# A transformer layer on 8 cores: loads of x, V and Q/K weights tied to later modulation steps, diagonals made on ScalarE

### What is the reference?

```python
mod = (silu(c) @ wmod).reshape(8, 6, 1, 1024)
sa, ca, ga, sb, cb, gb = (mod[:, i] for i in range(6))   # ga, gb then clamped away from zero
h = layernorm(x) * (1 + ca) + sa                         # x is 8 x 2048 x 1024, f32
x = x + ga * attention(h)                                # causal, 16 heads of 64, W_Q, W_K, W_V, W_O
h = layernorm(x) * (1 + cb) + sb
x = x + gb * moe(h)                                      # shared expert + top 1 of 8 experts, SwiGLU
```

### Which lines change?

The V weights, which were let go after modulation step 8 and counted by one semaphore, are let go after step 12, with a semaphore for each of four parts that TensorE waits for one by one. x tiles 0 and 1 are loaded after step 8 (before: tiles 0 to 3 after step 6, 4 to 6 behind the first row), tiles 2 to 6 after the last diagonal. The diagonals are made by ScalarE and no longer by VectorE. The statistics and normalisation of tile 0 stand between modulation steps. GpSimd fills V's ones at the start, asks for the second set of Q/K weights in its loop over tiles, and two later modulation weights (16, 17) wait for the eighth normalised tile.

```diff
@@ -242,7 +242,7 @@
         d_row = sem("d_row")
         d_bc = [sem(f"d_bc{i}") for i in range(6)]
         ld_x = [sem(f"ld_x{i}") for i in range(NXT)]
-        ld_wv = sem("ld_wv")
+        ld_wv = [sem(f"ld_wv{i}") for i in range(4)]
         ld_qk = [sem(f"ld_qk{i}") for i in range(2)]
         ld_xw = [sem(f"ld_xw{i}") for i in range(4)]
         st_xw = [sem(f"st_xw{i}") for i in range(4)]
@@ -260,8 +260,8 @@
             "a_ln", "a_rs", "g_nm", "a_nx", "v_mul", "g_h"))
         p_T, a_T, p_v, a_v, p_u, v_u, g_one, v_eps = (sem(n) for n in (
             "p_T", "a_T", "p_v", "a_v", "p_u", "v_u", "g_one", "v_eps"))
-        v_dg, p_bc, a_bc, g_ones = (sem(n) for n in (
-            "v_dg", "p_bc", "a_bc", "g_ones"))
+        a_dg, p_bc, a_bc, g_ones = (sem(n) for n in (
+            "a_dg", "p_bc", "a_bc", "g_ones"))
 
         p_s, a_exp, g_sel, p_pv, v_za, v_zb = (sem(n) for n in (
             "p_s", "a_exp", "g_sel", "p_pv", "v_za", "v_zb"))
@@ -360,6 +360,7 @@
                                  (w8, w8_h), (ebase, ebase_h),
                                  (tokid, tokid_h)):
                     e.dma_start(dst[:], src.ap()).then_inc(d_cst, 16)
+                e.wait_ge(a_nx, 8)
                 load_wm(16)
                 load_wm(17)
 
@@ -460,7 +461,7 @@
                 e.wait_ge(g_ones, 1)
                 for n in range(2 * DC):
                     v, c = n // DC, n % DC
-                    e.wait_ge(v_dg, n + 1)
+                    e.wait_ge(a_dg, n + 1)
                     for hf in range(2):
                         mm = e.matmul(
                             S2[v][:, hf * 512:(hf + 1) * 512]
@@ -490,14 +491,14 @@
                     mm.then_inc(p_u, 1)
 
                 def project_v(t):
-                    if t == 0:
-                        e.wait_ge(ld_wv, 64)
                     e.wait_ge(a_T, t + 1)
                     if t < 2:
                         e.wait_ge(a_bc, t + 1)
                     else:
                         e.wait_ge(a_v, t - 1)
                     for dc in range(DC):
+                        if t == 0 and dc % 2 == 0:
+                            e.wait_ge(ld_wv[dc // 2], 16)
                         for hf in range(2):
                             mm = e.matmul(
                                 S2[t % 2][:, hf * 512:(hf + 1) * 512],
@@ -780,19 +781,6 @@
 
                 e.wait_ge(d_c, 16)
                 e.activation(c_bc[:], c_bc[:], AF.Silu).then_inc(a_sil, 1)
-
-                e.wait_ge(v_mod, 6)
-                for t in range(4):
-                    load_x(t)
-                e.wait_ge(p_bc, DC)
-                e.copy(sa_bc[:], S2[0][:]).then_inc(a_bc, 1)
-                for t in range(4, NXT):
-                    load_x(t)
-                e.wait_ge(p_bc, 2 * DC)
-                e.wait_ge(v_eps, 2)
-                e.activation(ca_bc[:], S2[1][:], AF.Identity, bias=onec[:]
-                             ).then_inc(a_bc, 1)
-
                 def spread_of(k):
 
                     if k == 0:
@@ -812,6 +800,32 @@
                                  bias=nm[:, k:k + 1], scale=rs[:, k:k + 1]
                                  ).then_inc(a_nx, 1)
 
+
+
+                for n in range(2 * DC):
+                    e.wait_ge(v_mod, n + 1)
+                    if n == 0:
+                        e.wait_ge(d_id, 16)
+                    if n >= 2:
+                        e.wait_ge(p_bc, n - 1)
+                    e.activation(diag[n % 2][:], identb[:], AF.Identity,
+                                 scale=modc[:, n:n + 1]).then_inc(a_dg, 1)
+                    if n == 7:
+                        load_x(0)
+                        load_x(1)
+                    if n == 10:
+                        e.wait_ge(p_bc, DC)
+                        e.copy(sa_bc[:], S2[0][:]).then_inc(a_bc, 1)
+                    if n == 13:
+                        spread_of(0)
+                        normal(0, xt[0][:])
+                for t in range(2, NXT):
+                    load_x(t)
+                e.wait_ge(p_bc, 2 * DC)
+                e.wait_ge(v_eps, 2)
+                e.activation(ca_bc[:], S2[1][:], AF.Identity, bias=onec[:]
+                             ).then_inc(a_bc, 1)
+
                 def keep_hT(t):
                     e.wait_ge(p_T, t + 1)
                     o = (t % 2) * 512
@@ -830,8 +844,9 @@
                            ).then_inc(a_v, 1)
 
                 for t in range(NB):
-                    spread_of(t)
-                    normal(t, xt[t % NXT][:])
+                    if t:
+                        spread_of(t)
+                        normal(t, xt[t % NXT][:])
                     if t + NXT < NB:
                         e.wait_ge(a_nx, t + 1)
                         load_x(t + NXT)
@@ -1001,15 +1016,11 @@
 
                 for n in range(2 * DC):
                     modulate(n)
-                    if n == 0:
-                        e.wait_ge(d_id, 16)
-                    if n >= 2:
-                        e.wait_ge(p_bc, n - 1)
-                    e.wait_ge(v_mod, n + 1)
-                    e.tensor_scalar_mul(diag[n % 2][:], identb[:],
-                                        modc[:, n:n + 1]).then_inc(v_dg, 1)
+                    if n == 11:
+                        e.wait_ge(ld_x[0], 16)
+                        stats(0, xt[0])
                 for t in range(NB + 1):
-                    if t < NB:
+                    if 0 < t < NB:
                         e.wait_ge(ld_x[t % NXT], 16 * (t // NXT + 1))
                         stats(t, xt[t % NXT])
                     if t == 1:
@@ -1236,17 +1247,8 @@
                                 ).then_inc(ld_qk[fc % 2], 16)
 
                 e.memset(onesf[:], 1.0).then_inc(g_ones, 1)
-
-                e.wait_ge(v_mod, 8)
-                for i in range(4):
-                    e.dma_start(wv[:, i * 2048:(i + 1) * 2048],
-                                wv_h.ap()[:, i * 2048:(i + 1) * 2048]
-                                ).then_inc(ld_wv, 16)
-                load_qk(0)
-                e.dma_start(gwb[:], gw_h.ap()).then_inc(d_gw, 16)
                 e.memset(Vb[:].rearrange("p (b w) -> p b w", w=VW)
                          [:, :, 64:128], 1.0).then_inc(g_one, 1)
-                load_qk(1)
 
                 def minus_mean(k):
                     e.wait_ge(a_rs, k + 1)
@@ -1259,6 +1261,15 @@
                     if 2 <= k < NB:
                         e.wait_ge(p_T, k - 1)
                     e.tensor_add(dst, xn[k % 2][:], row[:]).then_inc(g_h, 1)
+
+
+                e.wait_ge(v_mod, 12)
+                for i in range(4):
+                    e.dma_start(wv[:, i * 2048:(i + 1) * 2048],
+                                wv_h.ap()[:, i * 2048:(i + 1) * 2048]
+                                ).then_inc(ld_wv[i], 16)
+                load_qk(0)
+                e.dma_start(gwb[:], gw_h.ap()).then_inc(d_gw, 16)
 
                 e.wait_ge(a_bc, 1)
                 for t in range(NB + 1):
@@ -1266,6 +1277,8 @@
                         minus_mean(t)
                     if t:
                         plus_row(t - 1, hb[(t - 1) % 2][:], sa_bc)
+                    if t == 8:
+                        load_qk(1)
 
 
                 for i, (fc, qc, pc) in enumerate(STEPS):
```

### What did one profiled run look like?

One profiled execution on the slowest core, in us unless ns is written; L12 is line 12 of the kernel. 1 busy time (PEld: TensorE's weight loads), 2 busy tenths in 40 slices (PEclk: granted clock), 3 DMA queues, 4 the chain that ended last, 5 costly groups with the idle time before them and its releaser, 6 DMA issues.

```text
span 1582.6 us, 23785 instructions; the slowest of 8 cores (1572.1 to 1582.6 us)
## 1 busy us (share of the span) xinstructions
PE 1393.4 (88%) x8080; PEld 718.8 (45%) x8080; DVE 581.6 (37%) x962; ACT 542.6 (34%) x823; POOL 361.2 (23%) x516
## 2 busy tenths in 40 slices
PE   3298999999999886992889999999999999999876
PEld 2144332233332244441547557566476475575432
DVE  6554565566443387321122132132232321322211
ACT  0355787787777755100211202101111022011010
POOL 2243222113211157401111120121112211210320
PEclk9999999999999998996899999999999999999997
DMA  9820344544122286999979969969779699689794
GB/s 272 223 68 1 106 99 117 146 125 129 54 41 54 44 260 175 183 112 166 190 135 186 168 130 190 177 129 194 157 151 186 143 190 171 129 182 173 135 179 113
DMA packets 67251, 228.75 MB, mean 145 GB/s; under 512 B 11328, under 2 KB 11328, under 8 KB 66752
## 3 DMA queue, kind: packets, MB, share of 16 engines
q0 software_dynamic: 41936, 146.87, 53.4%
q1 hardware_dynamic: 22896, 71.98, 14.5%
q10 hardware_dynamic: 2304, 8.39, 1.6%
HBM read 321.56 MB, written 39.88 MB: 228 GB/s over the span
## 4 chain that ended last, share of the span: by engine, by line
PE 68%; DMA 18%; DVE 4%; issue 4%; ACT 4%; POOL 1%; another core or an unknown queue 0%; SPq 0%; ACTq 0%; DVEq 0%; POOLq 0%
PE S L675 32%; PE ut L728 9%; PE z L728 6%; PE ut L484 6%; DMA ring<-wrt 5%; PE S L543 4%; PE z L567 4%; PE S L502 3%; DMA wf<-wmod 3%; PE z L572 3%; DMA wm<-wmod 2%; DMA xw<-x 2%; DMA y<-XR 2%; ACT PT L863 2%; DMA xs<-xs 1%
## 5 line engine op out<-in xcount | busy, mean ns | idle before, releaser
L675 PE MATMUL S<-XgT,ring 128*128 128x384 bf16 x2048 | 340.6, 329 | 12.6 <-DMA ring<-wrt 11.3
L907 ACT ACTIVATE sil<-S 128x384 f32<-128x384 f32 (+2 forms) x240 | 109.3, 456 | 697.3 <-PE S L675 688.6
L1191 DVE TENSOR_TENSOR act<-sil,S 128x384 bf16<-128x384 f32 (+2 forms) x240 | 122.3, 510 | 448.8 <-PE S L675 440.0
L675 PEld LDWEIGHTS S<-XgT,ring 128*128 128x128 bf16 x2048 | 200.8, 99 | 150.8 <-issue 22.7
L298 POOL DMA_DIRECT2D ring<-wrt x192 | 102.9, 538 | 587.2 <-PE S L675 448.0
L863 ACT ACTIVATE PT<-S 128x1024 bf16<-128x1024 f32 x224 | 213.3, 1029 | 48.3 <-PE S L543 47.8
L675 PE MATMUL S<-Hb,shw 128*128 128x256 bf16 (+1 forms) x1792 | 226.3, 288 | 3.1 <-DVE act L1191 3.1
L675 PEld LDWEIGHTS S<-Hb,shw 128*128 128x128 bf16 x1792 | 175.0, 98 | 54.2 <-issue 6.9
L1296 POOL TENSOR_SCALAR_AFFINE_SELECT PT<-PT 128x256 bf16<-128x256 bf16 x128 | 66.9, 532 | 305.0 <-ACT PT L863 253.0
L543 PE MATMUL S<-Qb,Kb 64*128 64x512 bf16 (+3 forms) x640 | 116.5, 358 | 13.5 <-ACT PT L863 10.9
L567 PE MATMUL z<-PT,Vb 128*128 128x512 bf16 (+1 forms) x320 | 116.0, 362 | 8.3 <-DVE stA L1031 5.8
(11 more groups left out here) (109 smaller groups left out, 1254.2 us busy)
## 6 DMA issues: line engine op xcount, KB each, us to landing
ring<-wrt POOLq DMA_DIRECT2D x192, 512.0 KB, 14.9
wm<-wmod SPq DMA_DIRECT2D x32, 512.0 KB, 5.3
shw<-wsh POOLq DMA_DIRECT2D x24, 512.0 KB, 16.9
wf<-wmod SPq DMA_DIRECT2D x16, 512.0 KB, 11.7
xt<-x ACTq DMA_DIRECT2D x16, 512.0 KB, 4.0
xw<-x SPq DMA_DIRECT2D x16, 512.0 KB, 5.7
y<-xw SPq DMA_DIRECT2D x16, 512.0 KB, 3.8
XR<-y SPq DMA_DIRECT2D x16, 512.0 KB
```

Of the source, the lines that this page charges most:

```text
L675: mm = e.matmul(out, w[:, m * 1024 + dc * 128: m * 1024 + (dc + 1) * 128], rhs, start=(dc == 0), stop=(dc == DC - 1), skip_group_check=True)
L907: e.activation(sil[q % 2][:, 0:n], S2[q % 2][:, 0:n], AF.Silu).then_inc(a_sl, 1)
L1191: e.tensor_mul(act[:, a0 + ic * n:a0 + (ic + 1) * n], sil[q % 2][:, 0:n], S2[q % 2][:, 512:512 + n]).then_inc(v_act, 1)
```

### What were the times without the change?

| | |
|---|---|
| median of 3 runs | 1587.26 us (1583.22 to 1666.55) |
| profiled execution, its own time | 1584.27 us |
| profiled execution, span of the slowest core | 1582.6 us |
| spans of the 8 cores | 1572.1 to 1582.6 us |
| TensorE busy | 1393.4 us (88% of the span) |
| VectorE, ScalarE, GpSimd busy | 581.6, 542.6, 361.2 us |
| DMA share of the chain that ended last | 18% |

### What was predicted before the run?

The kernel was taken as bound by its loads until the first V projection; that product near 51 us instead of 73.5, with all behind it shifting, gains about 23 us: 1564 us, range 1554 to 1577.

### What happened to the run time?

New time over old: 0.9935, so faster.

The kernel with the change took 1576.97 us (median of 19 runs, 1568.99 to 1734.9) beside 1586.59 us before (19 runs). The ratio is 0.9935, with a 95% interval of 0.9914 to 0.9956: faster by 10.3 us (7.0 to 13.6 us of 1586.59), less than half of the 23 that were forecast. The profiled execution took 1575.49 us, its slowest core 1573.9 us.

A forecast was written before the change was run, and what follows sets the result against it.

The forecast's parts named there:

- the 23 that were forecast: Whole kernel: about 23 us gained, as the first V product starts near 51 us instead of 73.5 and the rest shifts.
- the front is bound by its loads: Up to the first projection of V: loads sharing about 255 GB/s set the time, with 35.83 us waiting for modulation weights.
- The last modulation tile at about 39 us: Modulation weights at the start: 5.2 MB remain at 21.3 us, taking 16 to 20 us; last tile 18 us earlier.
- "About 6 us" for the load of x tile 2: Before the V stage: x tile 2, asked for only after the last diagonal, takes about 6 us to load.
- 6 us from x tile 2 to the first V product: Between x tile 2's load and V: 6 us, with ScalarE's first copy of transposed h behind tile 2's normalisation.
- The three steps of the forecast: Start to first V product: last modulation tile about 39 us, x tile 2's load 6, then 6 to the product; near 51.
- what follows shifts as a whole: Behind the first V product: TensorE is nearly always busy, so everything moves earlier together, about 23 us gained.
- The strongest way to a slower kernel, a starved V stage: V stage: late x tiles make all 16 tiles take 5.25 us instead of 3.45, 29 us lost against 23, near 1593 us.

### Why was the prediction right or wrong?

The main cause of the measured gain: the loads of x, V and Q/K weights no longer share the DMA engines with the modulation weights, so that the last of these is read at 40.2 us instead of 57.3, the first V product comes at 59.2 us instead of 72.8 as the mean of the cores, and the first score 13.4 us earlier. With the order of the loads alone changed, the first V product came at 59.4 us and the kernel took 0.9909 of the time before; with the diagonals on ScalarE, the early ones and the early tile 0 alone it came at 69.8 us and the time did not move measurably.

- **That the front is bound by its loads, and that the order of the loads is what counts: right.** Before the change the chain of waits held 35.83 us for modulation weights, and the two halves of the change, run by themselves, bear it out.
- **The last modulation tile at about 39 us: nearly right.** It was read at 40.2 us. The prediction added up six modulation tiles, two tiles of x and 1 MB of V weights at a mean rate between 255 and 330 GB/s. The number is better borne out than this working: with the V weights not loaded at all the tile was still read at 40.2 us.
- **"About 6 us" for the load of x tile 2, asked for behind the last diagonal: wrong, and this is the term that was mis-sized.** It took 10.6 us in the chain of waits. The prediction gives no working for the 6 us, and does not name what x 2 would find ahead of it: the rest of the V weights and the first Q/K weights, which it priced, where it counted them, by the bytes written at the rate of the other loads. They are read as f32 and turned into bf16, and a MB of them took 5.9 us of the DMA engines where a MB of x took 2.8; the trace before already showed 6.0 against 3.0. With the V weights not loaded x 2 was there at most 5.0 us after its issue, so their load is what it waited for. With the same 2 MB filled from a bf16 table, at 2.9 us for a MB, x 2 was used 8.6 us after its issue and not 10.8: the price makes part of the wait, and the rest goes with the V weights being ahead of x 2 at all. A sum made afterwards with the prices of the trace before comes near: by the issue of x 2 at 41.6 us GpSimd's queue had moved 1.26 MB of V weights, so 0.84 MB of V and 0.52 MB of Q/K weights at 6.0 us and x 2 itself (0.52 MB at 3.0) remained, 9.7 us, x 2 at 51.3 us (measured 52.2).
- **6 us from x tile 2 to the first V product: right.** It took 6.3 us from the end of that wait. The three steps of the forecast (39, then 6, then 6, in all 51 us) thus miss 2.6 us (x 2 was asked for at 41.6 us), 4.6 us (its load) and 0.3 us, the 7.5 us between 51 and 58.5 us on that core. With the V weights not loaded at all the first V product came at 53.3 us as the mean of the cores, near the forecast.
- **That what follows shifts as a whole: right within the spread of the cores.** The mean of the cores gained 13.6 us at the first V product, 13.4 at the first score and 11.9 at the last product of the experts; the metric gained 10.3 (7.0 to 13.6). With the order of the loads alone the mean span of the cores fell by 13.1 us. The difference between 13.4 and 10.3 is not resolved: the attention stage took between 370 and 383 us on the eight cores of one execution, the longest at a granted clock of 0.98, the shortest at 1.00, and the metric takes the slowest of eight.
- **The strongest way to a slower kernel, a starved V stage: did not come.** The forecast priced it at 29 us, with all 16 tiles as slow as the first. The first V tile took 5.46 us, the ones behind it 3.45, as before. x 2 did come late, but the later tiles kept ahead of TensorE: from the first V product to the first score it was 90.7 us, and 90.4 before.
- A rival was tested and fell: that x 2 was held by the four loads issued with it. Asked for alone, it still took 10.4 us. And letting x 2 and 3 go earlier, with x 0 and 1, only moved the wait: the last modulation tile then came 5.3 us later and the first V product 0.7 us earlier. As far as these runs show, what holds the front now is the sum of what is read ahead of the first V product.

### What carries over to other kernels?

Where a front is bound by loads, price each load by the engine time that its queue shows for a MB in the trace, not by its bytes at a mean rate: a load that converts f32 to bf16 cost twice a plain one here, 6 us against 3 for a MB written. Holding back what is not needed yet brings forward what is needed first, but the last load on the list still waits for the sum; look for the load that ends last in the new order before counting the gain. Work moved to another engine gains only where no load ends later: here it brought the first V product forward by 3 us with the old order of the loads, and by nothing with the new one, where x tile 2 came last.

### What did the runs show of the hardware?

GpSimd's queue had no higher price of its own: filled from a small bf16 table, without conversion, a MB took 2.9 us of the engines on it, 6.1 us with conversion. The Trainium skill says in "DMA: Bandwidth & Descriptors", section "SWDGE vs HWDGE vs iDMA", that a load which changes the type can only be issued by GpSimd; no run here tries another engine for it, and the price of the conversion was found in the traces.

With the order of the loads alone changed, VectorE had a diagonal and a modulation step in hand while GpSimd filled V's ones (7.01 us): they took 7.86 and 5.96 us instead of 0.29 and 1.22, and both ended 0.09 us after the fill. "SBUF — State Buffer" of the Trainium skill, section "Terms", says that the two engines contend for one pair of ports and that the loser is blocked for the other's whole instruction; the trace agrees in that VectorE's steps end right after the fill. Which of the two was held, and why the diagonal's record starts 0.8 us ahead of the fill, stays open. The last modulation step was read at most 0.5 us later for it.
